# Decoder layer on eight cores: no filler ahead of the first projections, tanh's two waits exchanged, VectorE's side work at other steps

## The edit

The nine fillers of 512 columns ahead of everything and the one behind the first transposes are taken out. ScalarE waits for TensorE first and for the ring second. The steps of `fill`, `keep` and of many pieces of VectorE are others, with those of ScalarE and TensorE that go with them; the four reciprocals of a group are cut 1:3:3:1 in place of 1:1:3:3. What each piece computes stays as it is.

```diff
--- before.py
+++ after.py
@@ -65,24 +65,28 @@
 SETS = sorted({s.set for s in CHUNKS})
 
 SUM_AT = [1, 2, 4, 6, 7, 8, 9, 10, 11, 12, 13]
-SUM_AT_VECTOR = [2, 3, 4, 5, 8]
+SUM_AT_VECTOR = [0, 2, 3, 6, 7]
 ROUND_AT = [17, 18, 19, 20, 21, 22, 23, 24, 26, 27, 29, 30, 31, 32, 33, 34, 36, 38, 39, 40, 42, 45, 52, 54]
-CLIP_AT = [21, 21, 23, 23, 24, 24, 25, 26, 28, 29, 31, 31, 32, 36, 36, 36, 38, 47, 47, 47, 56, 56, 57, 57]
-TERNARY_AT = [22, 23, 24, 25, 26, 27, 28, 29, 30, 31, 32, 33, 40, 41, 42, 43, 45, 50, 51, 52, 57, 58, 59, 60]
+CLIP_AT = [19, 19, 21, 21, 23, 23, 24, 25, 27, 28, 30, 31, 32, 34, 38, 39, 47, 47, 55, 56, 57, 57, 58, 58]
+TERNARY_AT = [20, 21, 22, 23, 24, 25, 26, 27, 29, 30, 32, 33, 37, 38, 41, 42, 50, 51, 56, 57, 58, 59, 60, 61]
 WARM_N = 512
 BUSY = 1400
 RING, GROUP = 16, 8
 GROUPS = T // GROUP
 
 
+FILL_AHEAD = [1, 2, 1, 2]
+KEEP_AFTER = [7, 7, 9, 7]
+
+
 def fill_step(j):
 
-    return GROUP * j - 2
+    return GROUP * j - FILL_AHEAD[j % 4]
 
 
 def keep_step(j):
 
-    return GROUP * j + GROUP - 1
+    return GROUP * j + KEEP_AFTER[j % 4]
 
 
 RING_READY = 1
@@ -277,7 +281,7 @@
         HALVES = 2
         s_hq, s_hqT = ([sem(f"{n}{q}") for q in range(HALVES)] for n in ("s_hq", "s_hqT"))
 
-        REC_PARTS = [0, 1, 2, 5, 8]
+        REC_PARTS = [0, 1, 4, 7, 8]
 
         def hb(t):
 
@@ -519,7 +523,7 @@
                 (-3, carry, rseg, cseg, s_retr, carried_r),
                 (-3, on_pool(gated_inp)),
             ], post=[(5, on_pool(centre3)), (6, rstd, 2), (9, gate_scales), (32, down_scale)],
-                late=[(5, on_pool(centre3)), (6, rstd, 2), (9, gate_scales), (26, down_scale)],
+                late=[(5, on_pool(centre3)), (6, rstd, 2), (9, gate_scales), (28, down_scale)],
                 once=[(4, residual_bias, FIRST)]
                 + weight_pieces(ternary, TERNARY_AT),
                 end=[(rstd, LAST, 2), (gate_scales, LAST), (down_scale, LAST)])
@@ -533,9 +537,9 @@
 
             def step(s, g):
                 k = g - s.first
+                wait(act, pe_rec, g + 1)
                 if g == 0 or g in RING_STEPS:
                     act.wait_ge(s_ring, ring_done(g))
-                wait(act, pe_rec, g + 1)
                 if g == T - 1:
                     state = states[s.p][:, :, k * B:(k + 1) * B]
                 else:
@@ -684,7 +688,7 @@
             ] + [(weight_sum, *mj) for mj in SUM_START] + [
                 (evac_k, SECOND), (evac_inp, FIRST), (evac_gate, FIRST),
             ], pre=[
-                (-47, evac_norm), (-33, evac_k), (-20, square_ctx), (-29, exp_decay), (-28, exp_key), (-27, exp_bonus), (-26, evac_v),
+                (-47, evac_norm), (-33, evac_k), (-30, square_ctx), (-29, exp_decay), (-28, exp_key), (-27, exp_bonus), (-26, evac_v),
                 (-21, evac_r), (-7, evac_inp), (-4, evac_gate),
             ], post=[
                 (9, quantise_x), (11, evac_xq), (14, silu_tanh, 0), (15, silu_tanh, 1), (19, silu_tanh, 2),
@@ -692,7 +696,7 @@
                 (32, quantise_h, 0), (33, quantise_h, 1), (34, evac_hq, 0), (39, evac_hq, 1),
             ], late=[
                 (9, quantise_x), (11, evac_xq), (14, silu_tanh, 0), (15, silu_tanh, 1), (19, silu_tanh, 2),
-                (20, silu_tanh, 3), (26, quantise_h, 0), (27, quantise_h, 1), (28, evac_hq, 0), (29, evac_hq, 1),
+                (20, silu_tanh, 3), (28, quantise_h, 0), (28, quantise_h, 1), (29, evac_hq, 0), (30, evac_hq, 1),
             ], once=weight_pieces(weight_sum, SUM_AT, SUM_SCALAR) + weight_pieces(round_weights, ROUND_AT), end=[
                 (take_silu_table,), (evac_xq, LAST), (silu, LAST, 0), (silu, LAST, 1), (silu, LAST, 2), (silu, LAST, 3),
                 (quantise_h, LAST, 0), (evac_hq, LAST, 0)])
@@ -1030,22 +1034,22 @@
                 (recurrence_weights, 1), (recurrence_weights, 2), (recurrence_weights, 3), (gated_inp, dve, FIRST),
                 (fill, 0),
             ], pre=[
-                (-50, stats1), (-48, on_dve(norm1)), (-31, scan_max), (-26, scan_q), (-25, bonus_q), (-23, scan_p),
-                (-23, reciprocal, 0), (-22, bonus_p), (-22, reciprocal, 1), (-21, reciprocal, 2),
-                (-20, reciprocal, 3), (-19, gate_y), (-17, retention),
+                (-50, stats1), (-48, on_dve(norm1)), (-31, scan_max), (-28, retention), (-27, scan_q),
+                (-26, bonus_q), (-23, scan_p), (-22, bonus_p), (-22, reciprocal, 0), (-21, reciprocal, 1),
+                (-20, reciprocal, 2), (-19, reciprocal, 3), (-19, gate_y),
                 (-15, residual1), (-14, stats2), (-12, on_dve(norm2)), (-10, retained),
             ], post=[
                 (2, residual2), (3, stats3), (7, absmax3), (8, scales3),
                 (16, gate_silu, 0), (17, hidden, 0), (19, gate_silu, 1), (19, hidden_max, 0), (20, hidden, 1),
-                (21, hidden_max, 1), (21, gate_silu, 2), (22, hidden, 2), (23, hidden_max, 2), (28, gate_silu, 3),
-                (29, hidden, 3), (30, hidden_max, 3), (31, hidden_scales), (46, residual3),
+                (21, hidden_max, 1), (21, gate_silu, 2), (23, hidden, 2), (24, hidden_max, 2), (27, gate_silu, 3),
+                (28, hidden, 3), (29, hidden_max, 3), (30, hidden_scales), (47, residual3),
             ], late=[
                 (2, residual2), (3, stats3), (7, absmax3), (8, scales3),
-                (16, gate_silu, 0), (17, hidden, 0), (17, gate_silu, 1), (18, hidden, 1), (19, hidden_max, 0),
-                (20, hidden_max, 1), (21, gate_silu, 2), (22, hidden, 2), (22, gate_silu, 3), (23, hidden, 3),
-                (23, hidden_max, 2), (24, hidden_max, 3), (25, hidden_scales), (31, residual3),
+                (16, gate_silu, 0), (17, hidden, 0), (18, gate_silu, 1), (19, hidden, 1), (20, hidden_max, 0),
+                (20, hidden_max, 1), (21, gate_silu, 2), (23, hidden, 2), (24, gate_silu, 3), (25, hidden, 3),
+                (26, hidden_max, 2), (26, hidden_max, 3), (27, hidden_scales), (31, residual3),
             ], once=[
-                (8, weight_totals, 0, 2), (15, weight_scales, 0, 2),
+                (9, weight_totals, 0, 2), (15, weight_scales, 0, 2),
                 (15, weight_totals, 2, 3), (19, weight_scales, 2, 3)]
                 + [(fill_step(j), fill, j) for j in range(RING_READY, GROUPS)]
                 + [(keep_step(j), keep_group, j) for j in range(GROUPS)]
@@ -1060,6 +1064,8 @@
 
         @block.tensor
         def _(pe):
+            pe.wait_ge(s_warm, 1)
+
             def keep_warm(n, spare=ps_rec[1], add=False):
 
                 for a in range(0, n, WARM_N):
@@ -1067,8 +1073,6 @@
                     pe.matmul(spare[:, 0:w], warm[:, 0:P], warm[:, 0:w], start=not add, stop=True,
                               skip_group_check=add)
 
-            pe.wait_ge(s_warm, 1)
-            keep_warm(9 * WARM_N)
             pe.wait_ge(s_ident16, 1)
 
             def step(s, g):
@@ -1264,8 +1268,8 @@
             ]
             late = [
                 (0, state_out, 0), (1, state_out, 1), (10, xq_T), (13, gate_up, 0), (14, gate_up, 1),
-                (18, gate_up, 2), (19, gate_up, 3), (27, hidden_T, 0), (28, hidden_T, 1), (29, down, 0),
-                (30, down, 1),
+                (18, gate_up, 2), (19, gate_up, 3), (29, hidden_T, 0), (30, hidden_T, 1), (30, down, 0),
+                (31, down, 1),
             ]
 
             def all_kvr(s, i):
@@ -1287,7 +1291,7 @@
                 if missing > 0:
                     once.append((g, keep_warm, missing, spare_bank(g),
                                  any(s.first - 5 <= g < s.first for s in CHUNKS[1:])))
-            run(step, start=[(norm1_T, FIRST), (keep_warm, WARM_N)]
+            run(step, start=[(norm1_T, FIRST)]
                 + all_kvr(FIRST, 0) + all_kvr(FIRST, 1) + all_kvr(FIRST, 2)
                 + [(norm1_T, SECOND), (keep_warm, 2 * WARM_N)] + all_kvr(SECOND, 0)
                 + [(keep_warm, 4 * WARM_N), (att_out, FIRST, 0), (att_out, FIRST, 1),
```

## The computation

```
x = x + rwkv(layernorm(x))            # k, v, r projections, a scan over time, output projection
q, c = layernorm(x), ctx
for t in range(128):                  # the recurrence, one step after the other
    r = decay * r + c[t] * c[t]
    inp = (q[t] * r) @ Wi.T + bi
    gate = sigmoid(inp @ Wg.T + bg)
    blended = gate * state + (1 - gate) * inp
    state = tanh(blended @ A.T + inp @ Bm.T)
    out[t] = state @ Wo.T + bo
x = x + out
x = x + bitlinear_ffn(layernorm(x))   # weights rounded to -1, 0, 1; activations to 8 bits; silu(gate) * up, down
```

## Where the time went without the edit

| | us |
|---|---|
| time, median of 3 runs | 182.78 (181.85 to 183.08) |
| the profiled execution's own time | 181.87 |
| its span (core 5, the slowest; granted clock 0.83) | 180.1 |
| span of core 0 of the same execution (granted clock 1.0) | 173.4 |
| TensorE busy on core 5 | 170.9 (95%) |
| VectorE busy on core 5 | 125.5 (70%) |
| ScalarE busy on core 5 | 82.1 (46%) |
| GpSimd busy on core 5 | 54.1 (30%) |

### Its profile

How to read it: one execution, slowest core, us unless ns; L and a number is a source line. 1 busy time by engine, 2 the same in 40 slices (tenths; PEclk the granted TensorE clock), 3 DMA queues, 4 the chain that set the end, 5 groups by cost and what they waited for, 6 DMA issues and landing times.

```text
span 180.1 us, 5769 instructions; the slowest of 8 cores (171.5 to 180.1 us)
## 1 busy us (share of the span) xinstructions
PE 170.9 (95%) x2288; PEld 133.6 (74%) x2288; DVE 125.5 (70%) x525; ACT 82.1 (46%) x293; POOL 54.1 (30%) x131
## 2 busy tenths in 40 slices
PE   7798789999999999989999999999999999999993
PEld 2496376986798988868998998769976667575541
DVE  4689365788776688999857698894665376745462
ACT  3444722765566777634245644223262333173421
POOL 4285102334136474762242662200222000002100
PEclk9998888888888888888888888888888888888899
DMA  5799940000000000000000000000000000000000
GB/s 95 255 319 329 329 166 0 5 0 5 0 4 2 4 4 2 4 0 4 0 5 0 4 0 5 32 0 4 2 4 2 4 29 4 0 4 31 4 0 29
DMA packets 3339, 7.59 MB, mean 42 GB/s; under 512 B 496, under 2 KB 1648, under 8 KB 2928
## 3 DMA queue, kind: packets, MB, share of 16 engines
q1 hardware_dynamic: 3312, 7.22, 12.8%
HBM read 6.69 MB, written 0.52 MB: 40 GB/s over the span
## 4 chain that ended last, share of the span: by engine, by line
PE 83%; DVE 7%; ACT 3%; DMA 2%; issue 1%; POOL 1%; SPq 0%; DVEq 0%; ACTq 0%
PE ps_rec L1067 27%; PE ps_rec L1090 14%; PE ps_a L1132 12%; PE ps_rec L1095 7%; PE ps_x L1108 5%; PE ps_rec L1182 4%; PE ps_gu L1224 4%; PE ps_f L1114 2%; PE ps_x L1246 2%; DMA wk<-in_wk 2%; PE ps_x L1114 2%; PE ps_gu L1233 1%; DVE st L837 1%; DVE rseg L784 1%; PE ps_x L1101 1%
## 5 line engine op out<-in xcount | busy, mean ns | idle before, releaser
L1067 PE MATMUL ps_rec<-warm 128*128 128x376 f16 (+1 forms) x256 | 80.8, 398 | 1.2 <-DVE warm L703 1.2
L543 ACT ACTIVATE ps_ring<-ps_rec 128x8 f32<-128x8 f32 x127 | 20.6, 163 | 68.1 <-PE ps_rec L1095 64.2
L1090 PEld LDWEIGHTS ps_rec<-gs_hi,a_hi 128*128 128x128 f16 x508 | 37.4, 97 | 14.6 <-DVE gs_hi L720 12.8
L1090 PE MATMUL ps_rec<-gs_hi,a_hi 128*128 128x4 f16 x508 | 43.0, 170 | 0.8 <-DVE gs_hi L720 0.8
L720 DVE SCALAR_TENSOR_TENSOR gs_hi<-tau,ps_ring 128x8 f16<-128x8 f32 x127 | 21.2, 167 | 29.7 <-ACT ps_ring L543 28.1
L1090 PE MATMUL ps_rec<-gs_hi,a_lo 128*128 128x4 f16 x508 | 41.3, 167 | 0.0
L1090 PEld LDWEIGHTS ps_rec<-gs_hi,a_lo 128*128 128x128 f16 x508 | 34.0, 100 | 1.4
L1067 PEld LDWEIGHTS ps_rec<-warm 128*128 128x128 f16 x256 | 23.4, 102 | 13.6 <-issue 11.1
L1095 PE MATMUL ps_rec<-gs_lo,a_hi 128*128 128x4 f16 x508 | 31.2, 167 | 0.0
L724 DVE TENSOR_TENSOR_SCAN gs_lo<-ps_ring,gs_hi 128x24 f16<-128x24 f32 x127 | 26.2, 206 | 4.3
L1095 PEld LDWEIGHTS ps_rec<-gs_lo,a_hi 128*128 128x128 f16 x508 | 22.0, 96 | 0.0
(11 more groups left out here) (174 smaller groups left out, 280.8 us busy)
## 6 DMA issues: line engine op xcount, KB each, us to landing
w_in<-in_gate SPq DMA_DIRECT2D x1, 1024.0 KB, 10.1
w_in<-in_up SPq DMA_DIRECT2D x1, 1024.0 KB, 12.4
w_in<-in_down SPq DMA_DIRECT2D x1, 1024.0 KB, 15.7
xin<-in_x SPq DMA_DIRECT2D x4, 128.0 KB, 10.4
cin<-in_ctx SPq DMA_DIRECT2D x1, 512.0 KB, 6.5
out<-ot SPq DMA_DIRECT2D x4, 128.0 KB, 1.7
wk<-in_wk SPq DMA_DIRECT2D x1, 256.0 KB, 4.1
wv<-in_wv SPq DMA_DIRECT2D x1, 256.0 KB, 4.3
```

Of the source, the lines that this page charges most:

```text
L543: act.activation(state, halves(ps_rec[s.p], s)[:, :, k * B:(k + 1) * B], ACT.Tanh, scale=1.0 / PRE_SCALE).then_inc(s_state, 1)
L1067: pe.matmul(spare[:, 0:w], warm[:, 0:P], warm[:, 0:w], start=not add, stop=True, skip_group_check=add)
L1090: pe.matmul(out(m), w[:, k2, m * P:(m + 1) * P], gs_hi[q][:, :, k2, 2], start=False, stop=False, skip_group_check=True)
```

## Measured

New time over old: 0.952, so faster.

| | before | after |
|---|---|---|
| time, median (range) | 182.43 us (181.85 to 183.08) | 174.08 us (173.74 to 174.48) |
| ratio, 95% interval | | 0.952 (0.948 to 0.956) |
| profiled execution: time, span of the slowest core | 181.87, 180.1 us | 174.29, 172.5 us |
| cores with a mean granted clock of 0.83 | 4 and 5 | none |
| span of core 5 | 180.1 us | 170.4 us |

The forecast was 181.6 us in a range from 177.5 to 183.6; the time fell by 8.35 us, seven times as much as forecast. In most executions of the kernel before, one to three pairs of neighbouring cores had a mean granted clock of 0.83 and ended last, and in two executions timed later in which no core did so that kernel took 175.7 and 176.2 us.

What follows compares the result with a forecast made beforehand. The prediction took a full TensorE, whose quota of columns sets the step, to bound the slowest core. Retention scan 0.6 us plus other moved pieces and merged ring steps 0.6 us gave 182.8 - 1.2 = 181.6 us, range 177.5 to 183.6.

Steps and rivals of the forecast that it cites:

- The filler of the start: Start, 1.18 to 5.20 us, ahead of the first projections at 7.08: had not raised the clock; removal counted 0.
- TensorE's quota of columns: Recurrence steps, slowest core: sets the step, untouched by the diff, so most of the respread acts where there is slack.
- the 1.2 us of gain: Whole forecast gain, 182.8 to 181.6 us: 0.6 for the retention scan, 0.6 for other moved pieces and merged ring steps.
- The retention scan: Crowded step in three groups: holds the next multiply back 0.4 us, 1.2 in all; moves to step 4, half counted, 0.6.
- The merged ring steps: Ring steps of the recurrence: with the other moved pieces, estimated at another 0.6 us, the size of the first term.
- the rest: The other moved pieces: counted together with the merged ring steps at an estimated 0.6 us.
- The strongest way to end slower: Projections from 10.60 us keep 1.19 us pace; about half of 4.6 us delays first step: 185.0; slower by over 1% 0.15.

## Afterwards

### Why the prediction was wrong

**Main cause.** The kernel became faster because its first projections no longer start on a TensorE whose clock filler has raised. With ten filler matmuls ahead of them, the projections began at 2.4 GHz at 6.2 to 7.6 us on some cores, and between 11.2 and 11.8 us the granted clock of one or more pairs of cores fell to 0.81 and stayed there through the recurrence. At that clock the 1400 columns of matmul in each step set the pace: on core 5 the first matmul of a step began 0.33 us (median) after the start of the multiply that it needs, on core 0, at full clock, 0.23 us. With only these fillers taken out, the kernel took 177.1 us where the unchanged one took 181.8 beside it. In the 16 executions of the four kernels whose traces show no early rise of the clock (the changed kernel, no filler, no filler with tanh's waits exchanged, four fillers for ten) no core fell to it; of the 22 executions timed in the experiments with all ten fillers and real data 17 did (11 of 13 of the kernel before, three of five with the filler put back into the changed kernel, three of four with the waits exchanged alone). With zeros in place of the first group's tokens, filler and early start kept, none of four fell, at 175.5 us. Where the unchanged kernel kept its clock it took 175.7 and 176.2 us, so 1.6 to 2.1 of the 8.35 us come at an equal clock and the rest is the low clock.

**The filler of the start had not raised the clock, so taking it away counts 0.** This step failed. It was read from core 0 alone, where four projections took 1.19 us at 7.08 us. On cores 4 and 5, the slow ones that the forecast was about, the first four took 0.68 us, at 6.21 and 7.09 us, and the next 0.61: there the filler had raised the clock. The granted clock of core 5 is 1.00 up to 11 us and 0.81 from 12 us on. The forecast took it from 28 us on alone, in the recurrence, where it is even and looks like a property of the core. Taking only the ten fillers out was worth 4.7 us.

**TensorE's quota of columns sets the step on the slowest core, so most of VectorE's respread acts where there is slack.** Right for a core at 0.81, and confirmed: with the exchange of tanh's waits alone, executions with the low clock took 181.7 to 182.5 us and the one without 174.0; with the whole change except the filler's removal, 182.1 to 182.4 against 173.7 and 174.6. So at the low clock even the 1.2 us of gain that the forecast still counted did not come. What failed is that the clock of 0.83 was taken as given. The binding limit was itself a product of the lines that the change takes out.

**The retention scan moves out of a crowded step: 1.2 us, half of it counted, 0.6.** About right for the scan itself, by the distances from tanh to tanh on core 0 at full clock, where an undisturbed step takes 0.96 us. The steps behind the scan's old place took 1.24, 1.78 and 0.97 us in the three groups, those behind its new place take 1.21, 0.95 and 0.96: 0.9 us less. The size per step was not 0.4 us each time: on core 5 the multiply behind the first scan started at 45.26 us, 0.50 us after the start of tanh where 0.20 is usual, so 0.3 us late. The respread also made new crowded steps: step 38 went from 1.02 to 1.61 us, step 80 from 0.97 to 1.43 and step 125 from 0.95 to 1.50. The whole respread is the difference between 125.9 us of recurrence (no filler, waits exchanged) and 125.4 us (after): 0.5 us, in time 174.8 to 174.1 us.

**The merged ring steps (fewer steps at which tanh also waits for the ring) and the rest: 0.6 us, an estimate from no row.** Wrong in what acts, and too small. Not the number of such steps, 34 before and 27 after, but the order of tanh's two waits counts: with the late one, TensorE's, written last, tanh starts 0.05 to 0.06 us later at 27 of the 34. The exchange alone took the recurrence from 127.5 to 125.9 us, and the time without filler from 177.1 to 174.8 us. Of these 2.4 us 1.6 are in the recurrence; the rest lies in when it starts, which differs by up to 2 us between cores of one execution, and possibly in a short fall to half the clock on one core without filler (next paragraph).

**The strongest way to end slower: the clock rises later, 2.3 us on top and 185.0 us in all.** The effect is real and smaller. Without filler core 0 ran its projections at 1.2 GHz until 13 us and took its first tanh at 30.3 us in place of 29.4; 177.1 us stands against 175.7 and 176.2 us of the kernel before in executions whose clock did not fall. So early filler was worth about 1.2 us there as long as no clock fell, and part of that may be a short fall of another kind: in the traced execution without filler the slowest core had a granted clock of 0.50 from 81 to 84 us, and its recurrence took 128.9 us where the other seven took 127.5 or 127.6. With the rest of the change in place the time is the same with filler (173.7 and 174.6 us) and without (174.1). When a pair falls to 0.81, the filler costs some 6 us.

**The sum.** 182.4 us; the low clock gone, with the later start paid: 177.1; tanh's waits exchanged: 174.8; VectorE's work respread: 174.1. It holds in this order only: with the low clock left in place the last two are worth nothing.

What stays open: why the fall comes in most executions and not in all. Both cores of a pair had an early start at 2.4 GHz in each of the three falls that a trace shows, and a core whose neighbour was still at 1.2 GHz kept its clock four times; but once, with the filler put back into the changed kernel, two neighbours both started early and neither fell. Nor is an early start told apart from a longer stretch of projections at 2.4 GHz: without filler the projections also reach 2.4 GHz, between 9.9 and 13.6 us, and no clock falls to 0.81, but fewer of them are left by then.

### What to carry to other kernels

When one core is slower at a lower granted clock, find the moment at which its clock fell and what all cores did just before, ahead of any reckoning in the stretch that the low clock rules; here the fall stands 17 us ahead of the loop that it slows. Filler that has the clock at its full level just as cores begin a dense piece of real matmuls can cost more than the slow start that it saves: here some 6 us for 1.2 us or less. And where an instruction in a serial chain waits for two engines, try the wait that ends last in both places: here its place was worth 0.06 us a step.

### What the runs showed of the hardware

- The granted clock fell in pairs of neighbouring cores (0 and 1, 2 and 3, 4 and 5, 6 and 7), one, two or three pairs in an execution, and different pairs from one execution to the next; the other pair of the same half of the chip often kept 1.0 (in the profile before, cores 4 and 5 at 0.83, cores 6 and 7 at 1.00 and 0.99). The Trainium skill, "TensorE: Matmul & The Clock Gate", section "Seeing it yourself", says that the whole die is taken down once a third core on it runs dense matmuls; here two cores of a die are, with the other two at full clock.
- A pair fell within 0.2 us of each other: with tanh's waits exchanged alone, core 4 had no matmul from about 10.5 to 11.67 us and its clock fell at 11.5 us; that of core 5, whose projections ran, fell at 11.3 us (each by its own core's time).
- Once fallen, the clock stayed at 0.81 for some 160 us, through 128 steps in which filler of zeros takes 61 of 133 us of TensorE on core 5; it rose again between 172 and 173 us, in the tail. In one execution (181.7 us, waits exchanged alone) two cores had means of 0.95 and 0.94, between the two; no trace shows when theirs fell or rose.
- A short fall of another kind came without an early rise of the clock: on core 1 the granted clock was 0.50 from 81 to 84 us, both with none of the ten early fillers and with four, and three steps took 1.48, 1.49 and 1.13 us in place of 0.96 (with none). What sets it off no run shows.
- The granted clock of a stretch does not always show 1.2 GHz: on core 0 before it reads 1.00 from 8 to 10 us, while four projections take 1.06 us in place of 0.61; on core 1 before it reads 0.50 for the same pace. The durations are the surer sign.
- A tanh with two waits, of which one had already been met, started 0.05 to 0.06 us later or not at all later, by which of the two was written last: it was later with the one still open written last (0.35 against 0.30 us behind the start of the last matmuls).
